# The order of maxima pairs and score pairs on TensorE in a fused attention and feed-forward kernel

**Trace summary.** One profiled execution on the slowest core, in us unless ns is written; L12 is line 12 of the kernel. 1 busy time (PEld: TensorE's weight loads), 2 busy tenths in 40 slices (PEclk: granted clock), 3 DMA queues, 4 the chain that ended last, 5 costly groups with the idle time before them and its releaser, 6 DMA issues. The chain is left out here.

```text
span 970.3 us, 19120 instructions
## 1 busy us (share of the span) xinstructions
PE 871.3 (90%) x6880; PEld 610.5 (63%) x6880; DVE 667.8 (69%) x1377; ACT 570.1 (59%) x1213; POOL 364.8 (38%) x419
## 2 busy tenths in 40 slices
PE   4778898999898899899999889889999999999996
PEld 4645455554555555455555444378898888888885
DVE  7687967768967768967776877465656566466532
ACT  4417567667667666667766847855545454444443
POOL 2004324434334524434533621344443444434332
PEclk9759999999899999999999989899999999999999
DMA  2464254366264366265356544130101011010000
GB/s 76 119 144 131 69 135 130 91 155 183 63 152 128 76 158 184 57 154 145 89 136 168 137 101 140 46 89 1 44 1 45 1 44 44 1 45 1 22 23 22
DMA packets 49773, 86.07 MB, mean 89 GB/s; under 512 B 10640, under 2 KB 12048, under 8 KB 49552
## 3 DMA queue, kind: packets, MB, share of 16 engines
q1 hardware_dynamic: 49392, 84.32, 32.2%
q10 hardware_dynamic: 288, 0.52, 0.2%
HBM read 46.29 MB, written 38.01 MB: 87 GB/s over the span
## 5 line engine op out<-in xcount | busy, mean ns | idle before, releaser
L1177 DVE TENSOR_REDUCE maxima<-ring 128x1 f32<-128x512 f32 (+3 forms) x640 | 366.0, 628 | 117.9 <-PE ring L549 64.3
L821 ACT ACTIVATE prob<-ring 128x512 f32<-128x512 f32 (+2 forms) x640 | 307.9, 568 | 100.3 <-PE ring L579 99.3
L975 POOL TENSOR_SCALAR_AFFINE_SELECT prob<-prob 128x512 f32<-128x512 f32 x128 | 82.5, 645 | 285.6 <-ACT prob L821 285.6
L539 PE MATMUL ring<-f_k_t,f_q_t 48*128 48x512 f32 (+3 forms) x768 | 144.5, 404 | 42.6 <-ACT prob L821 30.2
L579 PE MATMUL ring<-f_q_t,f_k_t 64*128 64x512 f32 (+3 forms) x768 | 149.5, 412 | 15.5 <-DVE maxima L1177 6.9
L1703 POOL TENSOR_TENSOR h<-h 128x512 f32<-128x512 f32 x64 | 90.4, 1412 | 187.1 <-ACT h L1628 187.1
L599 PE MATMUL u_ps<-prob,f_v_one 128*32 128x512 f32 (+3 forms) x1536 | 151.3, 513 | 1.5 <-ACT u_sb L806 1.2
L1831 DVE TENSOR_TENSOR h_lo<-h,h_hi 128x512 fp32r<-128x512 f32 x64 | 57.2, 894 | 134.0 <-ACT h_hi L1635 133.9
L539 PEld LDWEIGHTS ring<-f_k_t,f_q_t 48*128 48x128 f32 x768 | 76.3, 196 | 88.5 <-ACT prob L821 38.4
L579 PEld LDWEIGHTS ring<-f_q_t,f_k_t 64*128 64x128 f32 x768 | 70.4, 188 | 92.0 <-issue 46.1
L1624 ACT ACTIVATE h<-h_ps,f_bias_in 128x512 f32<-128x512 f32 x64 | 44.0, 688 | 84.4 <-PE h_ps L1533 84.4
(11 more groups left out here) (201 smaller groups left out, 1604.9 us busy)
## 6 DMA issues: line engine op xcount, KB each, us to landing
spill_dram<-turned_hi SPq DMA_DIRECT2D x62, 256.0 KB, 3.5
f_q_t<-spill_dram SPq DMA_DIRECT2D x64, 192.0 KB, 3.8
f_k_t<-spill_dram SPq DMA_DIRECT2D x64, 192.0 KB, 4.4
spill_dram<-turned_lo SPq DMA_DIRECT2D x64, 128.0 KB, 3.2
u_dram<-u_sb SPq DMA_DIRECT2D x32, 256.0 KB, 2.0
v_in<-u_dram SPq DMA_DIRECT2D x16, 256.0 KB
r_in<-r_dram SPq DMA_DIRECT2D x16, 256.0 KB
y_dram<-f_v_one SPq DMA_DIRECT2D x16, 256.0 KB, 2.0
```

The lines of the kernel that those rows point to most:

```text
L539: last = nc.tensor.matmul(to[parity][:, i * w:(i + 1) * w], q_t[rows, g % 2, slab, qt * P:(qt + 1) * P], k_t[rows, g % 2, slab, k0:k0 + w] ...
L821: nc.scalar.activation(prob[:, e % P_RING, parity, s0:s1, 0:w], bank(where, "scores", 2 * pair + parity)[:, 0:(s1 - s0) * w].rearrange("p ...
L975: nc.gpsimd.affine_select(out=tile, in_=tile, compare_op=ALU.is_ge, fill=0.0, base=0, pattern=[[0, HG], [1, P]], channel_multiplier=-1).th ...
L1177: nc.vector.tensor_reduce(maxima[qb][:, slot - KPB * qb, h0:h0 + 2 * many - 1:2], bank(where, "max", 2 * m + parity)[:, 0:many * w].rearra ...
```

**Old kernel.**

| | us |
|---|---|
| median of 3 runs | 973.22 |
| lowest, highest | 971.61, 973.47 |
| profiled execution, time | 972.06 |
| profiled execution, span | 970.3 |
| PE busy (share of span) | 871.3 (90%) |
| VectorE busy (DVE) | 667.8 (69%) |
| ScalarE busy (ACT) | 570.1 (59%) |
| GpSimd busy (POOL) | 364.8 (38%) |
| from 100 to 750 us: PE busy | 592.32 |
| from 100 to 750 us: DVE busy | 474.31 |
| from 100 to 750 us: ACT busy | 424.50 |
| mean granted TensorE clock | 0.965 of full speed |

**Reference program.**

```python
q = _layernorm(q, gq, bq)
k = _layernorm(k, gk, bk)
scores = jnp.einsum('nhld,nhmd->nhlm', q, k) * SM_SCALE
scores = jnp.where(causal, scores, NEG)
attn = jax.nn.softmax(scores, axis=-1)
out = jnp.einsum('nhlm,nhmd->nhld', attn, v)
...
x = x + _L0_attn_ref(_layernorm(x, axis=-1), ...)
x = x + _L0_ffn_ref(_layernorm(x, axis=-1), ...)
```

**Patch.** Within a step the first maxima pair is issued ahead of the first score pair, the second ahead of the second score pair, and a third behind that. In a step with one score pair, the first maxima pair is ahead of it and the others are behind it. The order in the queues of VectorE and ScalarE is unchanged. The banks are chosen anew by `take` in the new order.

```diff
                     maxes = list(max_pairs_of_step(e)) if n1 else []
                     pairs = len(step_pairs(e))
+                    for m in maxes[0:1]:
+                        max_pair(n + 1, g1, m, where)
                     score_pair(n, g, e, 0, where)
-                    for m in maxes[0:1] if pairs == 2 else maxes:
+                    for m in maxes[1:2]:
                         max_pair(n + 1, g1, m, where)
                     if pairs == 2:
                         score_pair(n, g, e, 1, where)
-                        for m in maxes[1:]:
-                            max_pair(n + 1, g1, m, where)
+                    for m in maxes[2:]:
+                        max_pair(n + 1, g1, m, where)
                     if e % PV_EVERY == PV_EVERY - 1:
```

**Outcome.** The kernel needs nearly the same time, 0.43% more.

| | kernel before | changed kernel |
|---|---|---|
| median of 20 runs, us | 972.88 | 977.42 |
| lowest to highest, us | 970.33 to 977.30 | 971.27 to 982.85 |
| profiled execution, span, us | 970.3 | 976.8 |
| profiled execution, mean granted TensorE clock | 0.965 | 0.954 |
| start of the attention's last projection, us | 534.13 | 534.49 |

The changed kernel is slower: the ratio is 1.0043, with a 95% interval of 1.0029 to 1.0056. The last three rows say where. At 565.26 us the two traces are level; 6.7 us are lost between there and the first feed-forward product, and the spans differ by 6.5 us. That stretch holds the end of unit 13, unit 14 (the last one that has maxima pairs, and the first without any projection for a later unit) and unit 15, which has no maxima pairs and so keeps its order.

The account below looks back on a forecast made before the run. PE was taken to set the pace in the attention; 13 to 14 us of maxima pairs' waits recovered, less 6 to 7 us of new waits, gave 7 us less: 966 us, in a range of 956 to 977 us.

Parts of the forecast that it names:

- What bounds the kernel: In the attention PE sets the pace, busy 592.3 of 650 us; maxima pairs wait 27.2 us for banks ScalarE's exponentials read.
- The wait itself: In the step at 411.27 us, the last pair's wait for its bank falls from 0.64 to 0.1 to 0.2 us.
- the size of what is gained: In the attention, 13 to 14 us recovered and 6 to 7 us given back, so 7 us less.
- new waits: 6 to 7 us given back: waits for VectorE, with its three-maxima-pair bursts, and ScalarE getting scores one maxima pair later.
- all 16 units were taken to be alike: Gains were taken over the whole attention; the slower case counted 0.4 us at three steps in each of 16 units.
- way to the other side: VectorE lags at last score pairs: 19 us of new waits against 13 recovered, so 979 us; chance of slower 0.24.
- the ring: With two score and two maxima pairs, a step asks for eight banks; its last pair reuses one of its first.

**Why the prediction was wrong.**

The prediction was 7 us less, 966 us; the kernel became 0.43% slower, 977.4 us against 972.9 us. The main cause is the new order in unit 14, the last one with maxima pairs: with the old order back in that unit alone the kernel took 970.4 us, 0.24% less than the kernel before.

**What bounds the kernel** was right: PE sets the pace, and a maxima pair waited longest for a bank that ScalarE's exponentials still read.

**The wait itself moved as forecast.** In the step that the prediction worked out, a wait of 0.1 to 0.2 us was forecast for 0.64, and 0.21 us was measured. Over 100 to 534 us the wait of the maxima pairs for exponentials, 25.2 us before, is no longer among PE's ring waits in the trace of the changed kernel.

**The first step that failed is the size of what is gained.** The prediction took half of the 27.2 us of waits, 13 to 14 us, as recovered and 6 to 7 us as new waits, 7 us net. Between 100 and 534 us nearly all of the maxima pairs' 25.2 us went, and more than forecast came back: the score pairs' waits for VectorE rose by 12.7 us (5.4 to 18.1) and those for ScalarE by 2.5 us (2.0 to 4.5), and the maxima pairs waited 1.2 us more for VectorE (1.9 to 3.1) and 2.0 us for the rows of the next sequence. The 0.64 us of one step was taken as the pattern, and step 4, with its three maxima pairs, goes the other way: with step 5 it is 0.47 us longer (5.52 to 5.99 us). An ordinary unit became 0.21 us longer (34.15 to 34.36 us). The units in which the next sequence's rows are transposed gained: from the last projection ahead of them to the one behind, 386.65 to 413.51 us before and 387.95 to 413.27 us after, 1.5 us less. As an estimate from these rows, three such units give 4.6 us and some eleven ordinary ones take 2.3 us back, about 2 us of gain in all. The timings agree: with the new order in every unit but unit 14 the kernel took 970.4 us, a ratio of 0.9976 (0.9960 to 0.9993). The traces do not show that gain: from the first step-6 projection of the attention to its last projection, the seven traced kernels with the new order there took 446.9 us on average (444.5 to 448.2), and the three with the old order 446.5 us (445.6 to 447.7). The seven were at half clock for 6.8 to 20.5 us between 100 and 534 us, the three for 3.4 to 6.8 us, and a stretch of 3.4 us at half clock made an ordinary unit of the new order 0.8 to 1.4 us longer.

**The second step that failed, and the one that decides, is that all 16 units were taken to be alike.** In unit 14, the last one with maxima pairs, the new order costs more than it gains in all the others. Putting the old order back in unit 14 alone took the ratio from 1.0043 to 0.9976: that the order in this unit is the main cause of the slowdown is shown. The other way round the effect is not complete: with the new order in unit 14 alone the kernel took 974.05 us, a ratio of 1.0018 (0.9990 to 1.0045), with five timings at 981.2 us and seven at 971.7 us. Why it costs less there is not known. The prediction's way to the other side, VectorE lagging at the last score pairs of every unit, named the direction but not the place, and that its 979 us lies near the measured 977.4 us is chance: in unit 14 it is ScalarE that score pairs wait for, 4.2 us in eight waits, where the old order had 1.5 us for score pairs and 1.2 us for maxima pairs. What sets unit 14 apart was not tested. It has no projections left to stand between its pairs; but unit 13 has only one, in its first step, and was no slower from there to the first output projection (31.13 us before, 30.77 us after, at granted clocks of 0.89 and 0.94).

**What the cost is made of** is shown in part:

- The low clock. In the profiled executions of the two kernels 4.9 of the 6.7 us are lost between the last block's transposes and step 8 of unit 14, which took 14.35 us before and 19.29 us after, 17.1 us of it at half clock. With the new order in unit 14 alone the same 83 matrix instructions took 14.13 us in an execution that had the full clock there. So in these traces the low clock costs 5.2 us in that stretch. The old order took 14.2 to 14.4 us there, with 3.4 us at half clock, so little is left for the order by itself.
- The new order in unit 14 brings such executions. Mean clocks below 0.960 were seen in 30 of 68 timings of the five kernels that have the new order in all of unit 14 with the banks of the kernel's own account, and in none of 105 timings of the three that have the old order there. In the changed kernel itself these 11 of 20 timings took 978.9 us and the other 9 took 974.1 us, 4.8 us apart, which is 2.6 us on average. The mean does not say where the clock was low; the long stretch was seen in the profiled execution. The Trainium skill, page "TensorE: Matmul & The Clock Gate", section "A second HAM failure mode: psum-queue depth-cycling", describes a kernel that cycles through PSUM banks, whose PE pauses briefly between groups of products and whose clock swings between its two levels. The trace has such pauses, 0.2 to 0.8 us at score pairs of unit 14, and a clock that is down twice there, for 17.1 and 3.4 us; it does not show that the one brings the other.
- A part of the loss is there at a high mean clock too: 974.1 us against 970.2 us, the mean with the old order in unit 14. From the first output projection to the first feed-forward product the new order took 68.5 us at full clock, and the old one 67.4 us at a clock of 0.97, so at least 1.1 us is the order's own. But with the new order in unit 14 alone the seven timings at a high clock took 971.7 us, no more than the kernel before (972.2 us), and their clock reached 0.975, where that of the kernel before never passed 0.967.
- The banks seem to carry a part of both. With the new order kept and the banks of unit 14 taken in turn the kernel took 972.9 us, 1.0012 times the kernel before, with 3 of 12 timings low, and the 4.2 us of waits for ScalarE became 0.2 us, with 3.4 us for VectorE instead. The prediction had read the ring as if each pair took the bank of the pair seven banks back; in unit 14 the kernel's own account had given second score pairs of steps 5 to 7 a bank of the first score pair of the same step, or of the pair just ahead, three to five allocations back.
- The steps seem to share it: with the old order in steps 4 to 11 of unit 14 it was 973.6 us, a ratio of 1.0009, about half of the way.

**What stays open** is how the order brings the low clock. Filling the 1.87 us wait of unit 14 with transposes, with products, and with products in the waits of steps 5 to 7 besides left the low clock in 5, 4 and 5 of 12 timings, so it is not idle time in these gaps alone; in the last case the profiled clock fell ahead of the fillers. With the new order in unit 14 alone PE waited 1.88 us in the same place and the clock stayed full in that execution, so the same gaps do not always bring it. The waits of 0.4 to 0.5 us in steps 0 to 3 were not filled.

**What to carry to other kernels.**

A reorder that removes a wait in the repeated part of a kernel should be costed in its last repetitions by themselves, where other work stands between the groups: here one unit of fifteen turned a ratio of 0.9976 into 1.0043. Where the banks of a ring are chosen when the program is built, read which use each bank is taken from before and after the reorder, and not only how many banks there are. With a change of half a per cent, look at the granted clock of every run: its two groups were 4.8 us apart, where the medians of the two kernels differ by 4.5 us.

**What the runs showed of the hardware that was not expected.**

- The same program came out with a low mean clock in about half of its executions (11 of 20, means of 978.9 and 974.1 us). The Trainium skill, page "TensorE: Matmul & The Clock Gate", section "What's actually happening", says that how many matmuls one kernel runs at the low clock at its start varies from run to run. The timings agree that the clock varies, and in the one that was profiled the longest low stretch behind the start began 584 us in.
- In the kernel with filler products in the 1.87 us wait and in the waits of steps 5 to 7, the granted clock was 0.53 over 10.2 us in which PE was shown as busy for 9.90 us, with filler products at its end. PE's matrix instructions are longer at the lower clock (two score products 0.79 us against 0.50), so a high busy share of PE is no sign that the clock is high.
- Half clock cost less than PE alone would ask for. Over the same 83 matrix instructions in the same order, 17.1 us at half clock made a stretch 5.2 us longer (14.13 to 19.29 us). As an estimate, the work of these 17.1 us would take PE 8.5 us less at full clock; the waits for the other engines took up part of it.
